# Zero products on TensorE ahead of and between the first products, and modulation products of 64 columns

## The edit

TensorE multiplies a column of zeros, spread to 128 x 128 by a stride of zero, with the same zeros (128 columns) into `decay_ps[:, 1, 3, 0:128]`, which nobody reads: 3 times before it waits for `c`, 10 times behind the turn of `c`, and 4 times between the turn of x and the product with w_in. Each float32 product is two instructions in the trace. The modulation products had the 2 columns of `c`, one for each sequence; now they take the same 2 columns 32 times over (64 columns), and VectorE reads the first copy of each.

```diff
+MOD_REP = T // (4 * N_SEQ)
...
+HEAD_WARM = (3, 10, 4)
...
+            def keep_busy(n, out, start):
+
+                for _ in range(n):
+                    pe.matmul(out, zeros[:, 0:1].broadcast_to([P, P]), zeros[:, 0:1].broadcast_to([P, P]),
+                              start=start, stop=False, skip_group_check=True)
+
             pe.wait_ge(consts_ready, 1)
+            keep_busy(HEAD_WARM[0], decay_ps[:, 1, SQ - 1, 0:P], True)
             pe.wait_ge(c_ready, 1)
             for f in range(FB):
                 last = pe.transpose(y_ps[:, 3, f * N_SEQ:(f + 1) * N_SEQ], c_sb[:, f * P:(f + 1) * P],
                                     ident[0:N_SEQ, 0:N_SEQ])
             last.then_inc(mod_made, 1)
+            keep_busy(HEAD_WARM[1], decay_ps[:, 1, SQ - 1, 0:P], True)
 
             def mod_columns(parts):
                 for i in parts:
                     for f in range(FB):
-                        last = pe.matmul(y_ps[:, 2, i * N_SEQ:(i + 1) * N_SEQ], wmod_sb[:, f, i * P:(i + 1) * P],
-                                         c_t[:, f, :], start=(f == 0), stop=(f == FB - 1))
+                        at = (i - parts[0]) * MOD_REP * N_SEQ
+                        last = pe.matmul(y_ps[:, 2, at:at + MOD_REP * N_SEQ], wmod_sb[:, f, i * P:(i + 1) * P],
+                                         c_t[:, f, None, :].broadcast_to([P, MOD_REP, N_SEQ]),
+                                         start=(f == 0), stop=(f == FB - 1))
                 last.then_inc(mod_made, 1)
 
             pe.wait_ge(c_ready, 2)
             pe.wait_ge(mod_w_loaded[0], 16)
             mod_columns(range(2 * SA, 2 * SA + 4))
             turn_x(0)
+            keep_busy(HEAD_WARM[2], decay_ps[:, 1, SQ - 1, 0:P], True)
             pe.wait_ge(front_loaded[0], 16)
             input_projection(0)
...
-            mod_ps = y_ps[:, 2, 0:12 * N_SEQ].rearrange("p (i b) -> p b i", b=N_SEQ)
+            mod_ps = y_ps[:, 2, :].rearrange("p (i r b) -> p r b i", r=MOD_REP, b=N_SEQ)[:, 0]
...
-                dve.tensor_copy(mod_cols[:, :, 2 * shift:2 * shift + 2], mod_ps[:, :, 2 * shift:2 * shift + 2])
-                return dve.tensor_scalar(mod_cols[:, :, 2 * scale:2 * scale + 2], mod_ps[:, :, 2 * scale:2 * scale + 2],
+                dve.tensor_copy(mod_cols[:, :, 2 * shift:2 * shift + 2], mod_ps[:, :, 0:2])
+                return dve.tensor_scalar(mod_cols[:, :, 2 * scale:2 * scale + 2], mod_ps[:, :, 2:4],
                                          1.0, None, ALU.add)
```

## What the kernel has to compute

```python
mod = (_silu(L0_c) @ L0_wmod).reshape(L0_c.shape[0], 6, 1, -1)
sa, ca, ga, sb, cb, gb = (mod[:, i] for i in range(6))
h = _layernorm(x) * (1 + ca) + sa            # x: 16 x 256 x 256
# attention part, per sequence:
h = gelu(h @ w_in + b_in)
xi, z = split(h @ in_w.T)                    # 512 + 512, for each direction
xi = silu(conv(xi)); dtr, B, C = split(xi @ xproj_w.T)   # 128, 16, 16
dt = softplus(dtr @ dt_w.T + dt_b)
# scan over 256 steps: s = exp(dt*A)*s + dt*xi*B ; y = sum(s*C) + xi*D
...
# then out_w, norm, w_out, gated residual; second norm; experts; gated residual
```

## Where the time went without the edit

| | |
|---|---|
| median of 3 runs | 346.01 us |
| the profiled execution's own time | 345.97 us |
| its span on the slowest core | 344.2 us (cores: 339.8 to 344.2) |
| busy over the span | TensorE 85%, GpSimd 81%, VectorE 77%, ScalarE 64% |
| chain that ended last | GpSimd 42%, TensorE 21%, VectorE 13%, issue 10%, ScalarE 9%, DMA 5% |
| TensorE busy from 0 to 7.5 us | 0.34 us (the turn of `c`, 3.12 to 3.46 us) |
| TensorE idle between the turn of x and w_in | 1.20 us, waiting for ScalarE |

### One profiled run, no edit

The page is one execution under the profiler, slowest core; times in us unless marked ns, Lnnn a source line. Parts: engine busy times, 40 slices in busy tenths (PEclk is TensorE's granted clock), DMA queues, the critical chain, the costliest instruction groups (busy, mean ns, idle before and its releaser), DMA issues.

```text
span 344.2 us, 4379 instructions; the slowest of 8 cores (339.8 to 344.2 us)
## 1 busy us (share of the span) xinstructions
PE 292.0 (85%) x1471; PEld 236.1 (69%) x1471; DVE 266.4 (77%) x325; ACT 219.1 (64%) x497; POOL 278.9 (81%) x179
## 2 busy tenths in 40 slices
PE   1899669969885889999597997959999699899895
PEld 1775538758763768887476885748888578768674
DVE  1189699789899899699887857699998688334663
ACT  4186659897587943689687608965597306634571
POOL 3891399999999997899999999799999956710163
PEclk9999969998999885999989898778999999999999
DMA  7952956605324042121303242121305000000100
GB/s 178 280 210 49 205 181 128 127 2 124 84 38 125 22 100 67 61 85 40 122 10 113 64 125 83 39 73 52 122 5 107 0 2 0 0 2 0 32 16 32
DMA packets 10097, 26.69 MB, mean 78 GB/s; under 512 B 1173, under 2 KB 3608, under 8 KB 9882
## 3 DMA queue, kind: packets, MB, share of 16 engines
q1 hardware_dynamic: 10070, 26.40, 28.6%
q10 hardware_dynamic: 4, 0.00, 0.0%
HBM read 25.74 MB, written 0.66 MB: 77 GB/s over the span
## 4 chain that ended last, share of the span: by engine, by line
POOL 42%; PE 21%; DVE 13%; issue 10%; ACT 9%; DMA 5%; SPq 0%; POOLq 0%; DVEq 0%; ACTq 0%
POOL h L585 26%; POOL h L597 11%; PE y_ps L1146 4%; DVE h L1460 3%; PE decay_ps L1244 3%; DVE decay_ps L1460 3%; DMA bc_all<-bc_scratch 2%; ACT decay_ps L841 2%; POOL u L566 2%; PE work_ps L1160 2%; PE work_ps L1277 2%; DMA h<-wmod_dram 2%; DVE xi L1444 1%; PE work_ps L1061 1%; PE work_ps L1077 1%
## 5 line engine op out<-in xcount | busy, mean ns | idle before, releaser
L585 POOL TENSOR_TENSOR h<-u,bc_all 128x1024 f32<-128x1024 f32 x63 | 148.0, 2367 | 16.5 <-DVE h L1673 13.2
L1146 PE MATMUL y_ps<-h,ident 128*128 128x256 f32 x512 | 130.4, 406 | 6.0 <-POOL h L597 6.0
L1146 PEld LDWEIGHTS y_ps<-h,ident 128*128 128x128 f32 x512 | 103.5, 206 | 24.9 <-POOL h L597 8.4
L841 ACT ACTIVATE decay_ps<-dt,neg_a 128x255 f32<-128x255 f32 x256 | 105.9, 460 | 5.7 <-DVE h L1460 5.6
L1460 DVE TENSOR_TENSOR_SCAN h<-decay_ps,h 128x1024 f32<-128x1024 f32 x32 | 73.0, 2282 | 11.4 <-ACT decay_ps L841 5.6
L1460 DVE TENSOR_TENSOR_SCAN decay_ps<-decay_ps,h 128x1024 f32<-128x1024 f32 x32 | 73.1, 2285 | 8.4 <-ACT decay_ps L841 8.1
L597 POOL TENSOR_TENSOR h<-h,bc_all 128x1024 f32<-128x1024 f32 x32 | 75.3, 2353 | 0.5 <-DVE h L1460 0.5
L1473 DVE TENSOR_TENSOR h<-decay_ps,bc_all 128x1024 f32<-128x1024 f32 x32 | 39.2, 1225 | 2.2
L1077 PE MATMUL work_ps<-h_t,in_w_sb 128*128 128x256 f32 x112 | 28.1, 400 | 3.9 <-ACT z L784 3.2
L629 POOL TENSOR_TENSOR h<-first_picked,h 128x512 bf16<-128x512 f32 x8 | 10.6, 1348 | 25.4 <-ACT h L891 25.4
L1077 PEld LDWEIGHTS work_ps<-h_t,in_w_sb 128*128 128x128 f32 x112 | 22.0, 200 | 8.2 <-ACT z L784 3.6
(11 more groups left out here) (183 smaller groups left out, 361.1 us busy)
## 6 DMA issues: line engine op xcount, KB each, us to landing
bc_all<-bc_scratch SPq DMA_DIRECT2D x32, 512.0 KB, 4.9
in_w_sb<-in_w_dram SPq DMA_DIRECT2D x4, 512.0 KB, 12.1
h<-wmod_dram SPq DMA_DIRECT2D x1, 1024.0 KB, 14.4
out_w_sb<-out_w_dram SPq DMA_DIRECT2D x1, 1024.0 KB
xproj_sb<-xproj_dram SPq DMA_DIRECT2D x1, 640.0 KB, 11.9
x_buf<-x_dram SPq DMA_DIRECT2D x2, 256.0 KB, 5.7
h<-wmod_dram SPq DMA_DIRECT2D x1, 512.0 KB, 6.2
dt_w_sb<-dt_w_dram SPq DMA_DIRECT2D x1, 512.0 KB, 13.2
```

The lines of the kernel that those rows point to most:

```text
L585: pool.tensor_tensor(states(s), u[d][:, j:j + 1, :].broadcast_to([P, SQ, T]), b_all[:, q % 2], ALU.mult).then_inc(w_done, 1)
L841: last = act.activation(decay_ps[:, k % 2, i, lo:hi], dt[d][:, j, lo:hi], ACT.Exp, scale=neg_a[:, d, j, SQ * q + i:SQ * q + i + 1])
L1146: last = pe.matmul(y_ps[:, j, :], ident[:], states(s)[:, i, :], start=False, stop=(q == NQ - 1 and i == SQ - 1), skip_group_check=True)
```

## Measured

New time over old: 0.9872, so faster.

The changed kernel takes 0.9872 of the time before (95% interval 0.9855 to 0.9889): 4.4 us of 346.01, with 3.8 to 5.0 in the interval, so about 341.6 us. The profiled execution took 342.21 us against 345.97. The spans of the eight cores in the profiled executions go from 339.8–344.2 to 333.2–340.4 us, on average from 341.65 to 337.03.

The account below looks back on a forecast made before the run. One chain bounds the first 18 us, with no engine full. Savings of 1.7 + 0.5 + 1.9 = 4.1 us, against zeros at worst 0.4 late and in_w's weights some tenths, were taken as 3.8 off: 342.2 us, range 340.6 to 345.0.

Parts of the forecast that it names:

- the 3.8 taken off: Whole kernel: the time the prediction subtracted for the earlier head, 3.8 us, giving 342.2 us.
- TensorE works at its lower level until 17 us, and zeros lift it: Head of the kernel: TensorE runs at its lower level; zeros lift it by about 7.5 us, shrinking the products there.
- The three savings: 1.7 + 0.5 + 1.9 = 4.1 us: Head: at the higher level modulation products shrink by 1.7 us, the turn of x by 0.5, w_in by 1.9.
- The ten zero products cost at worst 0.4 us: Before the modulation products: 20 instructions, 4.4 us at the slow rate, in a gap of about 4 us; at worst 0.4 late.
- The four zero products in the gap behind the turn of x: Before w_in: 0.9 us at the fast rate, fitting the 1.2 us for which TensorE waits for ScalarE.
- The lead passes to the end one to one: From the head to the end: what is saved ahead of 17 us should move everything behind it.
- In_w's weights might hold the chain by some tenths: At in_w: weights asked for at 3.5 us could hold the chain by some tenths once it comes 4 us earlier.
- 64 columns hide behind the weight loads, so they cost nothing: Modulation products: 64 columns instead of 2 hide behind the weight loads, so the added work is nearly free.
- zeros that lift nothing, 347.0 us: Head, strongest rival: zeros don't raise the clock; ten products end 0.4 us late, four cost 0.6 more: 347.0 us.

## Looking back

### Why the prediction was right, and where its terms were off

The prediction was 342.2 us (340.6 to 345.0), faster with a chance of 0.80. The ratio of 0.9872 (0.9855 to 0.9889) gives 341.6 us.

The main cause of the 4.4 us: the zero products bring TensorE from the lower of its levels (1.2 GHz) to the upper (2.4 GHz) before the first real products or within them, instead of at the end of the w_in product or behind it, and everything behind them, down to the first step of the scan, starts earlier; the rest of the kernel is as long as it was. Over the eight cores B and C are stored at 25.4 instead of 29.2 us, the first step moved from 37.9 to 33.3 and the span from 341.7 to 337.0, so from first step to end it is 303.7 us in both. The 3.8 us up to the store are the zeros' work; the further 0.8 up to the first step isn't, as the way of B and C was as short (7.9 us instead of 8.7) with 64 columns and no zeros, where nothing started earlier.

That the number came so close is in part luck. On the slowest core the head won 2.95 us and not the 3.8 taken off; 0.40 us in the way of B and C and 0.45 behind the first step, neither of them in the sum, made up the rest of its 3.8.

- *TensorE works at its lower level until 17 us, and zeros lift it.* Right. The same 16 instructions with the modulation weights took 3.55 us at 7.5 us and 1.95 at 34; with the zeros ahead they take 1.99 at 8.4 us. Without the zeros and with the wider products they took 3.65, w_in 3.75, and the kernel was not faster (ratio 0.9973, 0.9875 to 1.007). The Trainium skill, "TensorE: Matmul & The Clock Gate", section "What's actually happening", has the array at 1.2 GHz when it has been idle and at 2.4 GHz once it has been busy; by that rule the trace agrees, 3.76 us for w_in's eight instructions against 1.98. The falls below, one of them with TensorE busy, don't follow from it; there the measurement decides.
- *The three savings: 1.7 + 0.5 + 1.9 = 4.1 us.* About right. On the slowest core they were 1.56 + 0.51 + 1.78 = 3.85.
- *The ten zero products cost at worst 0.4 us.* Mis-sized: on the slowest core 0.91. The 20 instructions ran at the low level nearly to the last (4.57 us, where 4.4 was reckoned), and began 0.4 us later than the sum assumed, because `c` itself landed at 3.0 us. On the three cores where the level rose earliest they took 3.6 us. That cost nothing on two of them, but 0.6 us on the third, whose weights had landed at 6.1 us already. With seven products instead of ten this lateness went away, but three cores then lost the level behind the modulation products, and nothing was gained. The four zero products in the gap behind the turn of x did fit, as forecast (1.06 us, with 0.31 us of the 1.20 left).
- *The lead passes to the end one to one.* Right in the main, and tested: with w_in held back by 14 more zero products, at the upper level (w_in 1.89 us), the first step began at 36.1 us instead of 33.3, and the kernel took 344.3 to 344.4 us, against 341.0 to 342.2 for the changed kernel and 344.05 to 346.8 for the one before beside it. A gain from the later clock or from transfers out of step would have stayed. On the average core less comes through: the mean span was 340.6 us before, 339.1 with w_in held back and 337.4 in the changed kernel, 3.2 us for the 3.8 won up to the store of B and C. On single cores the two moves differ: the way of B and C back from DRAM took 5.1 to 7.7 us in the changed kernel on the six cores whose chain it is in (5.7 to 7.8 before), and the core that won 7.2 us at the first step (38.3 to 31.2) was only 1.3 us shorter at the end. What evens this out later was not looked into.
- *In_w's weights might hold the chain by some tenths.* They didn't: with the in_w product 2.9 us earlier on the slowest core, it still waited for ScalarE alone.
- *64 columns hide behind the weight loads, so they cost nothing.* Right (2.00 against 1.95 us for 16), but the prediction gave them no use either, and they seem to have one. With products of 2 columns behind the same zeros, the granted clock fell to 0.50 during them on one core and w_in took 3.40 us there; five of eight cores had it above 2.0 us. That was five of the six cores that had waited for the weights just before; with 64 columns and the same ten zero products, none of the twelve cores that had waited so, in four profiles, lost the level up to the end of w_in. The time stayed at that of the changed kernel (341.8 and 342.15 us): B and C were stored 1.0 us later on average, but their way to the first step was 0.9 us shorter in that execution. So no gain in time is shown for the columns.
- *What would have made it slower, zeros that lift nothing, 347.0 us,* didn't come: on every core of every kernel with the zeros, the 16 instructions of the modulation products ran at the upper level at least in part (1.8 to 2.6 us, where they take 3.5 to 3.7 at the lower).

There is a second limit to the first step: on two cores of the changed kernel it waited for VectorE, with the convolutions and the column picks, and not for the transfer of B and C (31.9 and 32.4 us). This path too starts behind w_in. From ScalarE's work on the w_in product to the first step it takes 18.7 us there, and 18.7 to 18.8 on three cores of the kernel with 64 columns and no zeros, so a faster head moves it along. It is a floor for what a faster way of B and C could give.

### What to carry to other kernels

When the first products of a kernel take twice what the same instructions take later on, look at TensorE's level first: here it was the cause, though the granted clock read 1.00, and each such product on the chain was worth about half its duration. The idle time that TensorE spends waiting for the first weights can be filled with products nobody reads. Size the filler by what comes before it as well (here `c`, which made it begin 0.4 us late on the slowest core), at the slow rate of one instruction, and by the core whose weights land first. And once the level is up, more columns for thin products may help to hold it where they are free: with 2 columns it fell on five of eight cores although TensorE was busy. They are no guarantee, since with 64 columns and seven zero products it fell on three.

### What the runs showed of the hardware

- TensorE rose at different moments on the eight cores of one execution: the same 20 zero instructions took 3.55 us on one core and 4.64 on two, 0.23 us each where the level stayed low.
- Zeros count as work for the level: with them ahead of the weights, the first real products ran at the upper level at least in part on every core (1.8 to 2.6 us for 16 instructions, against 3.5 to 3.7 without). On some cores it rose only after the zeros had run low to their end: 14 of them in 3.36 us (0.24 each), an idle wait of 1.00 us, and then the modulation products in 1.97 us.
- The level fell while TensorE was busy, in a run of 16 instructions with 2 columns each (granted clock 0.77, then 0.50, in the two stretches from 8 to 12 us) that followed a wait of 0.94 us, and once over an idle gap of 1.20 us (1.00, then 0.53), which it outlived on seven other cores.
- The granted clock in the profile read 1.00 throughout the first, slow products, and 0.50 only after a level that had been up fell again. A reading of 1.00 is no sign of the upper level at the start of this kernel.
- The lower granted clock of the later stages can reach into the head: it was 0.81 from 20 to 26 us on one core, where B and C were stored 1.2 us later than on cores at 1.00 that were equally far at 13.7 us.
